# Two chained expert layers on one core: stage one cut into sixteen pieces of two sequences, ranks placed among a later step's matmuls, and the first tiles' weights copied before their rows

**Profiler page.** The page is one execution under the profiler, slowest core; times in us unless marked ns, Lnnn a source line. Parts: engine busy times, 40 slices in busy tenths (PEclk is TensorE's granted clock), DMA queues, the critical chain, the costliest instruction groups (busy, mean ns, idle before and its releaser), DMA issues.

```text
span 241.1 us, 3554 instructions
## 1 busy us (share of the span) xinstructions
PE 212.0 (88%) x1107; PEld 168.3 (70%) x1107; DVE 149.9 (62%) x458; ACT 125.8 (52%) x178; POOL 165.4 (69%) x172
## 2 busy tenths in 40 slices
PE   7999999999996269989999999999999999998200
PEld 2768678668766248868888888888888888887100
DVE  3454275366756057869999999986666652213593
ACT  2566745744753026856677666666777623241000
POOL 6306527777777777587878778877887777776710
PEclk9999999999999555999999999999999999999955
DMA  6665546563711695099948966666699918414968
GB/s 171 195 208 169 132 160 198 134 197 123 230 59 45 210 372 234 25 367 366 357 165 284 384 254 238 235 224 230 236 329 371 360 58 263 184 50 137 361 228 325
DMA packets 25860, 53.45 MB, mean 222 GB/s; under 512 B 4936, under 2 KB 11344, under 8 KB 23794
## 3 DMA queue, kind: packets, MB, share of 16 engines
q1 hardware_dynamic: 19648, 42.55, 51.6%
q0 software_dynamic: 4544, 8.54, 10.2%
q10 hardware_dynamic: 1650, 2.16, 2.5%
HBM read 24.34 MB, written 13.02 MB: 155 GB/s over the span
## 4 chain that ended last, share of the span: by engine, by line
POOL 44%; issue 23%; PE 13%; DVE 8%; DMA 7%; ACT 2%; SPq 1%; POOLq 0%; ACTq 0%; DVEq 0%
POOL results L442 28%; POOL slots L435 16%; PE hp L852 4%; PE dd L863 3%; DMA w<-ffn 3%; DMA results<-rows,back_row 2%; PE hp L908 2%; DVE z L832 2%; DVE z L830 2%; PE tr L877 1%; DMA slots<-y_rows,slot 1%; DMA cexp_bias<-in_cexp_b 1%; ACT hs_raw L501 1%; PE misc L841 0%; DVE ffn L725 0%
## 5 line engine op out<-in xcount | busy, mean ns | idle before, releaser
L442 POOL DMA_INDIRECT results<-rows,back_row x78 | 93.0, 1193 | 24.8 <-issue 23.5
L435 POOL DMA_INDIRECT slots<-y_rows,slot x64 | 66.6, 1041 | 37.5 <-DVE slot L632 19.2
L908 PE MATMUL hp<-xs,w 128*128 128x512 f32 x192 | 52.7, 413 | 2.1 <-DMA w<-ffn 2.1
L501 ACT ACTIVATE hs_raw<-hp 128x1024 f32<-128x1024 f32 x32 | 32.8, 1026 | 33.2 <-PE hp L908 33.2
L908 PEld LDWEIGHTS hp<-xs,w 128*128 128x128 f32 x192 | 38.2, 200 | 11.2 <-issue 2.5
L739 DVE TENSOR_TENSOR hs<-hs_raw,hs 128x1024 fp32r<-128x1024 f32 x32 | 39.0, 1219 | 2.8 <-ACT hs L509 2.4
L509 ACT ACTIVATE hs<-hs_raw 128x1024 fp32r<-128x1024 f32 x32 | 33.9, 1061 | 0.5
L467 ACT ACTIVATE hs_raw<-hp,fc_bias 128x512 f32<-128x512 f32 (+1 forms) x36 | 22.8, 640 | 20.3 <-PE hp L852 20.3
L863 PE MATMUL dd<-cond,hs_raw 128*128 128x128 f32 x256 | 32.3, 278 | 0.0
L863 PEld LDWEIGHTS dd<-cond,hs_raw 128*128 128x128 f32 x256 | 30.0, 192 | 0.8 <-issue 0.8
L852 PE MATMUL hp<-xs_raw,fc 128*128 128x512 f32 (+1 forms) x72 | 29.6, 555 | 0.0
(11 more groups left out here) (142 smaller groups left out, 263.6 us busy)
## 6 DMA issues: line engine op xcount, KB each, us to landing
w<-ffn SPq DMA_DIRECT2D x16, 1024.0 KB, 5.5
picked<-slots SPq DMA_DIRECT2D x16, 264.0 KB, 2.8
ffn_raw<-in_wT SPq DMA_DIRECT2D x8, 512.0 KB, 4.7
z<-results SPq DMA_DIRECT2D x8, 512.0 KB, 7.2
narrow_w<-in_wT SPq DMA_DIRECT2D x7, 512.0 KB, 7.5
cond<-in_cexpT SPq DMA_DIRECT2D x32, 64.0 KB, 2.0
x_rows<-in_x SPq DMA_DIRECT2D x1, 2048.0 KB, 10.4
out<-z ACTq DMA_DIRECT2D x8, 256.0 KB, 2.9
```

The source lines that it names most:

```text
L435: pool.indirect_dma_start(out=slots, out_offset=bass.IndirectOffsetOnAxis(ap=slot[:, p, n:n + 1], axis=0), in_=y_rows[:, p % YB, k, r, :], ...
L442: pool.indirect_dma_start(out=results, out_offset=bass.IndirectOffsetOnAxis(ap=back_row[:, t, r:r + 1], axis=0), in_=rows[:, t % RB, r, :] ...
L501: act.activation(hs_raw[:, (NP + t) % 2, 1, g, :], hp[:, g, :], ACT.Gelu).then_inc(c_gelu, 1)
L908: mm = pe.matmul(hp[:, g, n * TILE:(n + 1) * TILE], w[:, t % WB, 0, part, f * P:(f + 1) * P], xs[:, (NP + t) % XB, v, :], start=m == 0, st ...
```

**Old kernel.**

- median of 3 runs: 246.32 us (244.56 to 248.92)
- the profiled execution: its time, its span: 242.82 us, 241.1 us
- PE busy: 212.0 us (88%)
- POOL busy: 165.4 us (69%)
- DVE busy: 149.9 us (62%)
- ACT busy: 125.8 us (52%)
- mean granted clock of PE: 0.94

**Reference program.**

```python
h = gelu(x @ fc1_w.T + fc1_b)                       # 4096 tokens, 128 -> 512
y = concat([h @ fc2_w.T + fc2_b,                    # 96 columns, shared
            h @ experts_w[idx[seq]].T + experts_b[idx[seq]]])   # 32 columns, one of 16 experts
scores = y @ router_w.T                             # 8 experts
top_v, top_i = top_k(scores, 2); routing = softmax(top_v)
for e in range(8):
    w_e = sum(where(top_i == e, routing, 0))
    out += gelu(y @ expert_w1[e].T) @ expert_w2[e].T * w_e
return x + out
```

**Modification.** All pieces now have 2 sequences, 16 in all (`PER`, `NP`). `cond` gets four sets for pieces of two, `y_rows` eight buffers, which takes the room that it took before. An input load still brings 4 sequences, one load for two pieces; the first is split so that piece 0's half comes first with a semaphore of its own (`s_first`).

- **PE**: `rank(p-2)` stands between the second and third up matmul of step p, where `rank(p-1)` stood at the end of the step. One filler matmul fewer; `spread_bias(0)` stands after `up(0)`, `spread_bias(1)` at the end of step 1. Behind the last step: `turn_in(0)`, `rank(14)`, `turn_y(15)`, `score(15)`, `tile_up(0, 0)`, `rank(15)`, `turn_in(1)`.
- **DVE**: in a step `y_first(p-1)`, `place_pairs(p-2)`, `expert_low(p-3)`, `choose` and `mark(p-1)`. The counts of the first 20 sequences stand at the end of step 11, their list at the end of step 12. Behind the last step `choose`, `mark` and `place_pairs` of the last piece stand ahead of tile 1's rows and tile 0's low part.
- **SP**: two experts' weights are loaded in each of the loop's first four rounds. In the last round SP waits for the first list and issues the three weight copies of tiles 0 to 2; their row loads follow, after the scatters have landed.
- **ACT**: `expert_high` one step later; the table load ahead of two small DMA issues.

```diff
-PIECES = (2, 2) + (4,) * (CHUNKS - 1)
-NP = len(PIECES)
+PER = 2
+NP = SEQS // PER
...
-LIST_PIECE = (5, 7, LAST)
+LIST_PIECE = (LAST - 6, LAST - 2, LAST)
...
-XB, YB, WB, PB, RB = 3, 4, 4, 5, 3
+XB, CB, YB, WB, PB, RB = 3, 4, 8, 4, 5, 3
...
+            for p in range(2, NP, 2):
+                experts = registers(itok_row[0:1, p * PER:(p + 2) * PER], 0, CEXP - 1)
+                load_cexp(p, experts[0:PER])
+                if p <= EXP:
+                    load_expert(p - 2)
+                    load_expert(p - 1)
+                load_cexp(p + 1, experts[PER:])
+                if p // 2 + 1 < CHUNKS:
+                    load_x(p // 2 + 1)
+
+                if p == NP - 2:
+                    sp.wait_ge(s_list, 1)
+                    sp.wait_ge(s_wlo, EXP)
+                    sp.sem_inc(s_go, 1)
+                    listed(0, LIST_WIDE[0])
+                    for t in range(LIST_WIDE[0]):
+                        load_weights(t)
...
                     pick(t)
-                    if t == 0:
-                        sp.wait_ge(s_wlo, EXP)
-                    load_weights(t)
+                    if n:
+                        load_weights(t)
...
             for p in range(NP):
+                if p:
+                    y_first(p - 1)
                 if p >= 2:
                     place_pairs(p - 2)
-                if p:
-                    y_first(p - 1)
-                if p >= 2 and p - 2 == LIST_PIECE[0]:
-                    early_counts(0)
-                    early_list(0)
+                if 3 <= p < EXP + 3:
+                    expert_low(p - 3)
                 if p:
                     choose(p - 1)
                     mark(p - 1)
-                    expert_low(p - 1)
+                if p == LIST_PIECE[0] + 2:
+                    early_counts(0)
+                if p == LIST_PIECE[0] + 3:
+                    early_list(0)
...
-            keep_clock(9)
-            spread_bias(0)
+            keep_clock(8)
             for p in range(NP):
-                up(p)
+                up(p, 0, 2)
+                if p >= 2:
+                    rank(p - 2)
+                up(p, 2, FB)
...
-                down(p, 1, PIECES[p])
-                if p:
-                    rank(p - 1)
+                down(p, 1)
+                if p == 1:
+                    spread_bias(1)
+                    pe.wait_ge(a_bias, 1)
 
             turn_in(0)
+            rank(LAST - 1)
             turn_y(LAST)
+            score(LAST)
             tile_up(0, 0)
+            rank(LAST)
             turn_in(1)
-            score(LAST)
             tile_up(0, 1)
```

**Forecast.** Bound: POOL up to the 56th scatter and PE, meeting at `turn_in(3)`. POOL's start (2.4) and supply (5.9) and PE's shorter waits put `turn_in(3)` 8.0 us earlier: 246.32 − 8.0 = 238.3 us, range 234.0 to 244.0.

**Effect.** Change in run time: -2.9%.

The changed kernel takes 238.16 us (median of 4 runs, 237.29 to 238.19), the kernel before 245.5 in the same comparison (4 runs, 244.56 to 248.92): a ratio of 0.9705, 95% interval 0.9649 to 0.976, so 5.9 to 8.6 us less. Some executions of a kernel take over 1.5% longer than its fastest one; the ratios leave these out, so that they are not the quotients of the medians. 238.3 was predicted. The profiled execution took 238.15 us, with a span of 236.4; before it was 242.82 and 241.1.

What follows compares the result with a forecast made beforehand.

Steps and rivals of the forecast that it cites:

- The bound: Stage two runs at PE's pace after `turn_in(3)`, so the end moves with its start, where POOL's and PE's clocks meet.
- The start: Start of stage one: less work ahead of `up(0)` and `down(0)` brings POOL's first scatter 2.4 us earlier, to 16.0.
- The supply: POOL in stage one: PE steps of 4.35 us against 5.3 us of POOL work remove two early waits, 5.9 us.
- PE in stage one: Fourteen steps of 4.35 us plus 2.2 for the list steps: stage one ends at 76.9 against 76.41, no gain.
- the second rival: PE's stage-one step is 4.95 us, the `rank` wait merely renamed: 243.2 to 245.6, say 244.4 us; chance 0.12.
- Tile 0's rows: Start of stage two: rows ready at 78.4 us, with the 40th scatter at 67.3 taking 7.3 to land.
- The third rival: Start of stage two: weight copies delay tile 0's rows to 85 or so, `turn_in(3)` to 103: 245.0 us; chance 0.07.
- From there to `turn_in(3)`: PE from tile 0's rows: 18.15 us of work without waits, mostly at half clock, reaching 96.5; 15.7 at full clock.
- The sum: `turn_in(3)` at 95.9 to 96.5 instead of 104.17, say 8.0 us earlier: profiled execution 234.8, time 238.3 us.
- The clock falls again: Rival: PE waits 3.2 us at `turn_in(3)`, then runs at half clock, 4.7 us lost: 242.7 us; chance 0.12.
- The ring: Rival, stage one: `turn_y` waits for DVE's places and low part, step 5.77 us: 255.8 us; chance 0.07.

Runs made afterwards that it cites:

- rank_at_end: The changed kernel with `rank(p-1)` back at the end of step p, behind `down`: 244.07 us, ratio 0.9964 to the kernel before.
- ranks_only: The kernel before with its thick pieces, only the ranks moved amid the up matmuls, plus a bounded register-list load: 247.32 us, ratio 0.9991.
- clock_and_list: The changed kernel with filler matmuls before `turn_in(0)` and behind the last `turn_y`, and the second list's registers read earlier: 238.24 us, ratio 0.9694.
- b_again: The kernel before again, with only SP loading the finished-tile register list, with bounds: 244.59 us, ratio 0.9869.
- copies_behind: The changed kernel with each of the first three weight copies behind its tile's row load again: 240.22 us, ratio 0.972 to the kernel before.
- one_copy_ahead: The changed kernel with only tile 0's weight copy ahead of the rows, those of tiles 1 and 2 behind their row loads: 240.8 us, ratio 0.9736.
- clock_kept: The changed kernel with 14 filler matmuls on PE ahead of `turn_in(0)`: 238.04 us, ratio 0.963 to the kernel before.
- a_again: The changed kernel again, with only SP loading the finished-tile register list, with bounds: 238.06 us, ratio 0.9707 to the kernel before.
- low_first: `clock_and_list` with DVE's `picked_low(1)` straight behind `mark(LAST)`, last places behind `tile_low(0, 0)`, PE's `rank(LAST)` behind `tile_up(0, 1)`: 240.66 us, ratio 0.9828.
- start_as_before: The changed kernel with nine fillers and the first bias spread ahead of `up(0)`, the second behind, ACT's table load behind two DMA issues: 239.19 us, ratio 0.9732.

**Why the prediction was right, and where it was not.**

**The bound.** That the end moves with `turn_in(3)`, and that POOL's chain and PE's meet there, is borne out by every run of the table.

**POOL.** The start was mis-sized: the first scatter is at 17.08, not 16.0, because the second bias spread keeps PE for 1.05 us (13.55 to 14.60), not 0.5, and the first gelu waits 1.60 us for its bias load, which the bounds had but not the value taken. The supply was right: a step of 4.32 us against 4.35, no wait for `slot`. From the 1st to the 40th scatter it takes 53.0 us and not 51.3: between 30 and 52 one scatter in each step takes 1.49 us instead of 0.96. The 56th is at 90.25, not 88.8.

**PE in stage one.** The steps with the list take 5.36 and 5.30 us, about 1.0 longer as reckoned, and stage one ends at 77.3 (76.9 predicted). That this needed the ranks' move was the point of the second rival: `rank_at_end` is that rival, with a step of 5.0 and 244.07 us where it gave 4.95 and 244.4 (its `turn_in(3)` is at 105.51, though, beyond the rival's 101.0 to 103.5, in part for the copies named above). And `ranks_only` shows that the move alone is worth nothing: all the rest of the change without it gives a ratio of 0.9964, the move without the rest 0.9991, both 0.9707. That rest lets POOL go 7 us earlier, and costs PE 10 us of stage one (86.9 for 76.4). Which part of the rest is needed besides the thin pieces was not taken apart: no run has thin pieces with DVE's old order, or thick pieces with the new one.

**Tile 0's rows** are the term that was furthest off: `turn_in(0)` at 82.12, not 78.4. Of the 3.7 us, 2.8 are the 40th scatter (70.07 for 67.3) and 1.4 its landing (8.66 for the 7.3 of the worst row); from landing to rows it was 0.4 less. The third rival, copies in the way, is to that extent what happened, with `turn_in(0)` at 82.1 and not at 85. The Trainium skill, "DMA: Bandwidth & Descriptors", section "Issuing engines are not separate DMA queues", has the transfers of all issuers interleave on the same engines; the landing times of 2.3 us without copies and 6.6 to 8.7 with them agree.

**From there to `turn_in(3)`** it took 17.34 us for the 18.15 predicted: the waits of 2.09 and 1.16 went as forecast, and the clock rose between 89 and 90, not between 96 and 97. The wait of 1.75 us for `picked_low(1)` that was foreseen at full clock is the 1.60 of `clock_and_list`. What the prediction did not see is that DVE's list sets half of this stretch, so that half clock costs only 0.6 us of it. Nor do tile 3's rows set its end: 7.0 us behind the 56th scatter, as in the kernel before, they would be there at 97.3 (an estimate), and PE came at 99.46.

**The sum.** `turn_in(3)` comes 4.7 us earlier, not 8.0, and so does the end of the profiled execution. That the time was met to 0.2 us is luck, two errors of some 3.4 us that cancel. The profiled execution was forecast at 234.8 and took 238.15. The median was put 3.5 above it, as in the kernel before; in the changed kernel the two are the same (238.15 and 238.16). The 242.82 of the kernel before lies below all 45 of its timed runs here (lowest 242.85), so that its profile understates the gain. The second pair of profiles shows more: `turn_in(3)` 5.6 us earlier (104.50 to 98.91), and the rest of stage two 2.1 shorter, as in `b_again` the clock falls again behind the wait of 2.77. A late start like that of `ranks_only`, 2.9 us at the first scatter, is another part of such a spread. Whether these are what lengthened the other runs of the kernel before was not seen, as they left no trace. So the sign and the two chains that meet at `turn_in(3)` were right, and the size was not.

**The clock falls again** did not happen in the changed kernel, since its PE comes to `turn_in(3)` after the rows. It did in `b_again`, `copies_behind`, `one_copy_ahead` and `ranks_only`, with waits of 2.64 to 4.35 us, and cost 1.2 to 2.5 us there (rest of 138.2 to 139.5 against some 137.0), not the 4.7 of the rival. The Trainium skill, "TensorE: Matmul & The Clock Gate", section "HAM oscillation — how this bites in real kernels", has the engine pay again at each such wait; these four agree, and the wait of 1.16 in the earlier trace rows had left no mark. One wait's length does not tell it all: in `clock_kept` the clock fell at 85 behind waits of 0.58 and 0.65. **The ring** through DVE did not close: no step waits for it, but those with the list.

**What to carry to other kernels.**

When two chains meet at one instruction, a change that hastens one pays only if it does not slow the other: cut the pieces for the engine that starves, then look which wait the thinner step of the other engine can no longer hide, and move that one too. A transfer that is issued early to be out of the way runs beside something else; ask which landing it stretches. And before a stall or a slow clock is filled, look for the engine whose list runs without a pause through the same stretch.

**What was not expected of the hardware.**

The same first matmuls do not always take the same time. `up(0)` took 1.89 us in the changed kernel and 1.96 in `a_again`, 2.54 in `low_first`, and 2.94 to 3.18 in the other five kernels that begin with eight fillers. The granted clock reads 1.00 from 4 to 8 us all the same, in the changed kernel as in `rank_at_end` (3.02 us) and `copies_behind` (3.18 us); PE's timelines of the changed kernel and of `copies_behind`:

```profile
4.52 1.89 PE L863 MATMUL hp<-xs_raw,fc 128*128 128x256 f32 x8
```

```profile
4.58 3.18 PE L861 MATMUL hp<-xs_raw,fc 128*128 128x256 f32 x8
```

With nine fillers and a bias spread ahead it took 1.99 or 2.00 in three profiles and 3.51 in that of `ranks_only`. So the start is worth up to 1.5 us at the first scatter with eight fillers (16.97 to 18.42) and up to 2.9 with nine, without any edit; differences of this size between the profiles in the table are read with that in mind, `start_as_before` above all, though its own `up(0)` took 2.00.

The scatters of 1.49 us stand beside DVE's low part of the weights (`L731`). POOL's and DVE's timelines of the changed kernel:

```profile
30.23 1.49 POOL L439 DMA_INDIRECT slots<-y_rows,slot  x1 [0.31 <-issue]
```

```profile
29.66 1.22 DVE L731 TENSOR_TENSOR ffn<-ffn_raw,ffn 128x1024 fp32r<-128x1024 f32 x1
```

Six follow each other in this way, 4.32 us apart, and end with the low parts. That the two engines get in each other's way was not tested.
